# Three edits to the last mixture-of-experts layer of a two-layer transformer: finer waits, a later place for the second biases, and a last layer norm shared out anew

**Profiler page.** How to read it: one execution, slowest core, us unless ns; L and a number is a source line. 1 busy time by engine, 2 the same in 40 slices (tenths; PEclk the granted TensorE clock), 3 DMA queues, 4 the chain that set the end, 5 groups by cost and what they waited for, 6 DMA issues and landing times.

```text
span 509.1 us, 11530 instructions
## 1 busy us (share of the span) xinstructions
PE 471.6 (93%) x4065; PEld 354.7 (70%) x4065; DVE 379.5 (75%) x980; ACT 395.3 (78%) x768; POOL 297.0 (58%) x244
## 2 busy tenths in 40 slices
PE   6568999999999999999999999998789888999993
PEld 5346777777777777777777777795567665767773
DVE  4857667776776776776776777768978789899987
ACT  4798898998998998998998899934645658787771
POOL 3586675787888787887788888832720002241102
PEclk9699999999999999999999999998999999999998
DMA  6579999999999999999799999992000003343211
GB/s 162 159 134 193 204 199 188 189 203 192 177 224 221 208 195 224 183 209 199 170 191 186 161 189 181 184 182 84 2 2 0 2 1 84 84 105 84 43 22 44
DMA packets 252793, 72.06 MB, mean 142 GB/s; under 512 B 234320, under 2 KB 251584, under 8 KB 252736
## 3 DMA queue, kind: packets, MB, share of 16 engines
q1 hardware_dynamic: 250832, 70.67, 70.2%
q10 hardware_dynamic: 1904, 0.66, 0.5%
HBM read 12.58 MB, written 0.52 MB: 26 GB/s over the span
## 4 chain that ended last, share of the span: by engine, by line
PE 65%; DVE 10%; ACT 3%; issue 3%; POOL 1%; DVEq 0%; ACTq 0%; POOLq 0%
PE ps L1304 19%; PE ps L1322 7%; PE ps L1324 7%; PE ps L1323 7%; PE ps L1575 2%; PE ps L1577 2%; PE ps L1576 2%; PE ps L1560 2%; PE ps L1562 2%; PE ps L1561 2%; PE ps L1232 2%; PE ps L1522 1%; PE ps L1342 1%; DVE mid L1145 1%; PE ps L1344 1%
## 5 line engine op out<-in xcount | busy, mean ns | idle before, releaser
L428 POOL TENSOR_TENSOR phl<-probs,phl 128x768 f16<-128x768 f32 x128 | 210.1, 1643 | 64.3 <-ACT phl L590 63.6
L882 DVE TENSOR_REDUCE neg_max<-ps 128x1 f32<-128x768 f32 x128 | 121.7, 951 | 42.9 <-PE ps L1304 42.8
L582 ACT ACTIVATE probs<-ps,neg_max 128x768 f32<-128x768 f32 x128 | 115.6, 903 | 7.4 <-DVE neg_max L882 2.4
L1304 PE MATMUL ps<-kv,qkh 128*128 128x512 f16 (+1 forms) x512 | 105.5, 329 | 7.3 <-ACT qkh L576 4.2
L590 ACT CAST phl<-probs 128x768 f16<-128x768 f32 x128 | 106.5, 832 | 3.8
L1322 PE MATMUL ps<-ptT,kv 128*128 128x256 f16 x384 | 104.7, 273 | 0.0
L1324 PE MATMUL ps<-ptT,kv 128*128 128x256 f16 x384 | 104.7, 273 | 0.0
L1323 PE MATMUL ps<-ptT,kv 128*128 128x256 f16 x384 | 104.7, 273 | 0.0
L1304 PEld LDWEIGHTS ps<-kv,qkh 128*128 128x128 f16 x512 | 46.8, 98 | 28.7 <-ACT qkh L576 7.3
L1304 PE MATMUL ps<-kv,qkl 128*128 128x512 f16 (+1 forms) x256 | 63.2, 329 | 0.0
L423 POOL TENSOR_TENSOR rstd<-var_e,minus_half 128x4 f32<-128x4 f32 (+2 forms) x14 | 14.5, 1034 | 76.0 <-DVE var_e L812 65.0
(11 more groups left out here) (199 smaller groups left out, 957.8 us busy)
## 6 DMA issues: line engine op xcount, KB each, us to landing
ptT<-phl SPq DMA_TRANSPOSE x128, 3.5
w_in_sb<-in_L_ffn_w_in SPq DMA_DIRECT2D x16, 128.0 KB, 2.8
mid<-in_L_ffn_w_out SPq DMA_DIRECT2D x16, 128.0 KB, 2.7
w1n<-in_L_ffn_w SPq DMA_DIRECT2D x6, 256.0 KB, 3.1
w2n<-in_L_ffn_w SPq DMA_DIRECT2D x6, 256.0 KB, 3.3
w<-in_L_xattn_Wkv SPq DMA_DIRECT2D x1, 896.0 KB, 5.9
ctx_sb<-in_ctx SPq DMA_DIRECT2D x3, 256.0 KB, 7.6
w1n<-in_L_ffn_w SPq DMA_DIRECT2D x4, 128.0 KB, 2.7
```

What stands on the lines that cost most here:

```text
L428: pool.tensor_tensor(lo, probs[:, j, :], hi, ALU.subtract).then_inc(probs_low_ready, 1)
L582: nc.scalar.activation(probs[:, j, :], S_PS[j][:, 0:NK], ACT.Exp, bias=neg_max[:, j:j + 1], accum_out=den[:, 2 * (n % 8) + j, :]).then_inc ...
L882: nc.vector.tensor_reduce(neg_max[:, j:j + 1], S_PS[j][:, 0:NK], op=ALU.max, axis=AX.X, negate=True).then_inc(max_ready, 1)
L1304: last = mm(S_PS[j][:, lo:hi], w[:, n % 2, q], keys[:, b, lo:hi], start=start, stop=w is qkl, skip_group_check=True)
```

**Starting point.**

- median of 3 executions: 513.48 us (511.82 to 514.76)
- the profiled execution's own time, and its span: 510.9 us, 509.1 us
- mean granted TensorE clock over the span: 0.984
- TensorE busy over the span: 471.6 us (93%)
- VectorE, ScalarE, GpSimd busy: 379.5, 395.3, 297.0 us
- store of tiles 0 to 3 (256 KB): issued by ScalarE at, landing: 505.24 us, 2.2 us later
- stores of tiles 4 to 7 (two of 128 KB): landing after issue: 1.8 us
- GpSimd, minus mean times rstd, 4 columns (L435): 0.198 us
- VectorE, four gated additions of a half (L1154), from 426.76 us: 1.12 us
- from one downward product's start to the next, 485 to 487 us: about 0.055 us
- scalings by ScalarE of tiles 0 to 3 (L781), from 501.89 us: 1.27 us

**Task.**

```python
x = x + ffn(layernorm(x))          # ffn, with hidden = layernorm(x):
for e in range(8):
    cw  = sum(where(topk_idx == e, topk_w, 0))      # 0 for tokens that did not choose e
    y   = gelu(hidden @ w1[e].T + b1[e]) @ w2[e].T + b2[e]
    out = out + y * cw[:, None]
out = layernorm(out + hidden) * ln_w + ln_b
```

**Patch.** There are three edits. `down` waits for each low part `hl` of its half ahead of the products that use it, in place of one wait for all four. `gates_b2` moves behind the next stage of products on TensorE, and its addition on VectorE moves accordingly. For tiles 0 to 3 of the last norm, VectorE's centring is left out; GpSimd makes `shift` = -mean * rstd, ScalarE computes acc4 * rstd + shift, and GpSimd multiplies by the norm's weight and then adds `xb` (the residual with the norm's bias); GpSimd's reciprocal root for tiles 6 and 7 now stands between its multiplication and its addition.

```diff
@@ -229,7 +229,8 @@
         gatesT_made, gatesT_ready, gates_b2_made, gates_b2_added = sems("gatesT_made gatesT_ready gates_b2_made gates_b2_added")
 
         xb_ready, out_centred, out_ready = sems("xb_ready out_centred out_ready")
-        out_first_scaled, out_first_ready = sems("out_first_scaled out_first_ready")
+        out_minus_mean_ready, out_shift_ready = sems("out_minus_mean_ready out_shift_ready")
+        out_first_scaled, out_first_weighted, out_first_ready = sems("out_first_scaled out_first_weighted out_first_ready")
 
         def load(eng, dst, src, s):
             eng.dma_start(dst, src).then_inc(s, 16)
@@ -524,14 +525,20 @@
                     pool.tensor_tensor(xb[:, :, :], x_cur[:, :, :], rows1[:, 3, :].unsqueeze(1).broadcast_to([P, NT, D]),
                                        ALU.add).then_inc(xb_ready, 1)
             rsqrt_half(0, norm_var_ready, 5, norm_rstd_ready)
-            for q in range(2):
-                pool.wait_ge(norm_var_ready, 6 + q)
-                v = slice(4 + 2 * q, 6 + 2 * q)
-                rsqrt(rstd[:, v], var_e[:, v], norm_rstd_ready)
-                if q == 0:
-                    pool.wait_ge(out_first_scaled, 4)
-                    pool.wait_ge(xb_ready, 1)
-                    pool.tensor_tensor(acc4[:, 0:4, :], acc4[:, 0:4, :], xb[:, 0:4, :], ALU.add).then_inc(out_first_ready, 1)
+            pool.tensor_scalar(minus_mean[:, 0:4], mv[:, 0:4, 0], -1.0, None, ALU.mult).then_inc(out_minus_mean_ready, 1)
+            pool.wait_ge(norm_rstd_ready, 5)
+            pool.wait_ge(out_minus_mean_ready, 1)
+            pool.tensor_tensor(shift[:, 0:4], minus_mean[:, 0:4], rstd[:, 0:4], ALU.mult).then_inc(out_shift_ready, 1)
+            pool.wait_ge(norm_var_ready, 6)
+            rsqrt(rstd[:, 4:6], var_e[:, 4:6], norm_rstd_ready)
+            pool.wait_ge(out_first_scaled, 4)
+            pool.tensor_tensor(acc4[:, 0:4, :], acc4[:, 0:4, :], rows1[:, 2, :].unsqueeze(1).broadcast_to([P, 4, D]),
+                               ALU.mult).then_inc(out_first_weighted, 1)
+            pool.wait_ge(norm_var_ready, 7)
+            rsqrt(rstd[:, 6:8], var_e[:, 6:8], norm_rstd_ready)
+            pool.wait_ge(out_first_weighted, 1)
+            pool.wait_ge(xb_ready, 1)
+            pool.tensor_tensor(acc4[:, 0:4, :], acc4[:, 0:4, :], xb[:, 0:4, :], ALU.add).then_inc(out_first_ready, 1)
 
 
         @block.scalar
@@ -775,10 +782,10 @@
             for e in range(E):
                 expert(e, e % 2)
 
-            act.wait_ge(norm_rstd_ready, 5)
+            act.wait_ge(out_shift_ready, 1)
             for t in range(4):
-                act.wait_ge(out_centred, t + 1)
-                nc.scalar.activation(acc4[:, t, :], acc4[:, t, :], ACT.Copy, scale=rstd[:, t:t + 1]).then_inc(out_first_scaled, 1)
+                nc.scalar.activation(acc4[:, t, :], acc4[:, t, :], ACT.Identity, bias=shift[:, t:t + 1],
+                                     scale=rstd[:, t:t + 1]).then_inc(out_first_scaled, 1)
             act.wait_ge(out_first_ready, 1)
             load(act, out_v[:, 0:4, :], acc4[:, 0:4, :], out_first_stored)
 
@@ -1173,12 +1180,12 @@
                     route(1, bank(7, 0, NT * E).rearrange("p (t e) -> p t e", t=NT))
                 else:
                     add_expert(e - 1, 1, static)
+                low_hidden(e, 1, static)
                 if static and s == 1:
                     add_b2(0)
-                low_hidden(e, 1, static)
+                add_expert(e, 0, static and s == 0)
                 if static and s == 1:
                     add_b2(1)
-                add_expert(e, 0, static and s == 0)
 
             half_variances(1, LN_EPS, norm_var_ready)
             low_hidden(0, 0, True, (0,))
@@ -1204,7 +1211,7 @@
 
                 dve.wait_ge(norm_rstd_ready, count)
                 for t in range(lo, hi):
-                    dve.wait_ge(out_centred, t + 1)
+                    dve.wait_ge(out_centred, t - 3)
                     nc.vector.scalar_tensor_tensor(acc4[:, t, :], acc4[:, t, :], rstd[:, t:t + 1], xb[:, t, :],
                                                    ALU.mult, ALU.add).then_inc(out_ready, 1)
 
@@ -1212,7 +1219,6 @@
             for t in range(4):
                 last_stats(t)
             half_variances(0, LN2_EPS, norm_var_ready)
-            centre(0, 4)
             for q in (0, 2):
                 add_expert(E - 1, 1, False, (q, q + 1))
                 last_stats(4 + q)
@@ -1565,13 +1571,14 @@
 
                 if c == 0:
                     pe.wait_ge(expert_w2T_landed[s], 16 * (e // 2 + 1))
-                pe.wait_ge(units_low_ready, e * 8 + (4 * c + 4))
                 for q in range(4):
                     if q % 2 == 0 and not (static and e == 0 and c == 0):
                         pe.wait_ge(expert_added, e * 8 + (4 * c + q - 2))
                     o, tok = bank(4 + q // 2, (q % 2) * D, (q % 2 + 1) * D), slice(q * P, q * P + P)
                     for f in range(FT):
                         w = slice(f * D, f * D + D)
+                        if q == 0:
+                            pe.wait_ge(units_low_ready, e * 8 + (4 * c + f + 1))
                         mm(o, hh[:, c, f, tok], w2Th[:, s, w], start=f == 0, stop=False)
                         mm(o, hh[:, c, f, tok], w2Tl[:, s, w], start=False, stop=False)
                         last = mm(o, hl[:, c, f, tok], w2Th[:, s, w], start=False, stop=f == FT - 1)
@@ -1592,12 +1599,12 @@
                     pe.wait_ge(b2_loaded, 16 * NT)
                     transpose(ps[0:NT * E, 7, 0:P], gates[:, :, :].rearrange("p t e -> p (t e)")).then_inc(gatesT_made, 1)
                 down(e - 1, 1 - s, 1, first)
+                up(e, s, 1)
                 if first:
                     gates_b2(0)
-                up(e, s, 1)
+                down(e, s, 0, first)
                 if first:
                     gates_b2(1)
-                down(e, s, 0, first)
 
             def expert_0():
 
```

**Forecast.** The prediction took TensorE to be almost gapless through the last layer, with the last norm's stores setting the end. Second biases 0.7 us and last norm 0.7 us gave 1.4 us: 513.48 + 1.4, about 514.9 us, range 512.6 to 517.2.

**After the run.** The edit cost 0.83% of the run time.

The changed kernel takes 516.32 us (median of 12 runs, 515.1 to 517.83) where the kernel before takes 511.82 us (12 runs): ratio 1.0083, 95% interval 1.0069 to 1.0097. The profiled execution has a span of 513.2 us, against 509.1 before.

A forecast was written before the change was run, and what follows sets the result against it.

The forecast's parts named there:

- the class that was called likeliest: Whole kernel: time within 0.5% of the kernel before, chance 0.75; faster by over 0.5% had 0.07, slower 0.18.
- the three terms: Whole kernel: finer waits change nothing, second biases cost 0.7 us, the last norm moves the end by about 0.7 us.
- the second biases: TensorE before expert 2: the second product needs the first bias addition, so expert 2 begins about 434.1 against 433.41, 0.7 us later.
- the end of the first bias addition: VectorE, behind the low parts of expert 1's second half: put at about 432.3 us.
- The wait for the transposed gates: TensorE: the 0.99 us wait goes, since the upward products now run there.
- The last norm: End of kernel: the first half's store becomes the last, moving the end about 0.7 us, from 509.1 to 509.8.
- the store of the first half: Last norm: its addition ends about 507.1 us, where the store was issued at 505.24; with 2.2 us to land, it becomes last.
- VectorE's end: Last norm: VectorE loses 1.13 us of centring but, with the last root 0.3 us earlier, ends only 0.3 us earlier.
- The finer waits: TensorE's downward products: no change, since they wait first for a bank freed after all four low parts are ready.
- The strongest way to slower: TensorE's short products: each of 48 added waits costs some 50 ns, adding 2.5 us, giving 517.4 us; rated low.

**Why the prediction was right in direction and too small.**

The forecast was 1.4 us slower, 514.9 us, with three chances in four for a change within 0.5%. The measured time is 516.32 us, 0.83% slower: inside the range given, 512.6 to 517.2, but outside the class that was called likeliest; slower by over 0.5% had a chance of 0.18. That the time lies in the range is in part luck. The forecast stood on 513.48 us, the median of three executions, where twelve gave 511.82; the measured change, 4.5 us where 1.4 were forecast, would have made 518.0 us from 513.48. Two of the three terms were too small.

**The main cause: the second biases.** With their products and additions alone put back where they were, the kernel took 512.92 us, 3.4 us less than with the whole change, and the trace from expert 0 to the last gated additions had its old length to 0.01 us, where the whole change made it 2.74 us longer. The forecast had a part of the mechanism and gave it 0.7 us: TensorE would have to wait until both bias additions, now behind the low parts (the float16 remainders of the hidden units, made by VectorE) of expert 1, had emptied PSUM bank 7, which later experts use as well, and expert 2 would begin 0.7 us later. Two steps failed.

- The start of expert 2 came 1.47 us later (434.88 us in place of 433.41). The forecast put the end of the first bias addition at 432.3 us; it was 432.85, because VectorE's last two low parts, which stand ahead of it, took 2.26 us in place of 1.50. GpSimd's pass over the weights of expert 3 ran beside them, from 430.29 us: ScalarE, sooner done with expert 1, had handed it these weights at 430.21 us in place of 432.26. In the kernel before the pass ran beside the bias addition and the gated additions, which have one operand in PSUM and were not longer than usual:

```profile
430.96 1.50 DVE L1145 TENSOR_TENSOR mid<-ptT,mid 128x512 f16<-128x512 f32 x2
...
432.34 1.16 POOL L515 TENSOR_TENSOR wparts<-w1n,wparts 128x512 f16<-128x512 f32 x1 [8.77 <-ACT wparts L639]
```

  No run moved this pass alone, so its part is read from the traces. Another 0.25 us went into handing over, for which the forecast's sum had nothing: the second product began 0.15 us after the first addition, and expert 2 0.06 us after the second. The four gated additions that stand ahead of the second addition cost nothing; they ended at 434.02 us, the product at 434.09.
- The forecast had no term for the clock. TensorE stood still for 1.63 us, made one pair of float32 products, and stood still for 0.78 us; the granted clock fell to 0.50 and stayed there for about 3 us, so that the first products of expert 2 started 0.43 us apart in place of 0.22. With the two waits filled with products that nobody reads, expert 2 started just as late, but the clock stayed at 1.00 and the time was 514.73 us, 1.6 us less; in the trace the clock is worth 1.39 us. So the later start and the lower clock have about equal parts. The Trainium skill's page "TensorE: Matmul & The Clock Gate", section "What's actually happening", names two states of the clock, 1.2 GHz (cold) and 2.4 GHz (warm); the trace agrees, with 0.50 and 1.00 in full stretches and values between them only where a stretch holds a change.

The wait for the transposed gates (0.99 us) did go, as forecast. It had cost the kernel before no more than itself: the clock stayed at 1.00 after it.

**The last norm.** The forecast was 0.7 us: VectorE would end 0.3 us earlier, but the store of the first half would become the last. With the last norm alone put back the kernel took 515.03 us, 1.3 us less, and the stretch after the last gated additions was 10.87 us, as before, where the changed kernel has 12.25. So this term was half of what it measured. The late store was there: it was issued 9.21 us after the last gated additions began, where it had been 7.03, and it landed 2.2 us later. With the 0.4 us from the last landing to the end of the span, it alone would have cost about 0.95 us, an estimate from these rows. But it was not the last. VectorE's own last store was issued 0.41 us after it, and that sets the end.

The step that failed is VectorE's end: forecast 0.3 us earlier, it came about 1.0 us later, measured from the last gated additions. One centring took 1.39 us and one scaling 1.34, in place of 0.34, each while a pass of GpSimd over four tiles ran. The late root on GpSimd was not the reason: with the root put ahead of the multiplication the time was 516.45 us and the scalings took 3.21 us. With both passes left out the kernel took 513.75 us, and every one of these operations took about 0.34 us again; that run also takes the late store away, so the part of the hold in the 1.36 us, about 0.4, is an estimate. The Trainium skill's page "SBUF — State Buffer", section "Who interferes with whom", says that a VectorE instruction with two SBUF inputs contends with a GpSimd instruction that reads SBUF, and that the one that comes second is blocked until the first ends; the trace agrees, with 1392 ns against 343. In the kernel before, GpSimd's one pass (503.96 to 505.22 us) met the gated additions (expert outputs times gates), which read PSUM, and the statistics, which read one tile; only a small operation of VectorE was caught at its end (0.33 us in place of 0.17).

Operations with one SBUF operand were caught too: that small one, and a float32 to float16 cast. In both kernels one cast took 1.20 us, beside a pass of GpSimd (from 422.41 to 423.57 us in the kernel before), where the next took 0.42; in the kernel before:

```profile
422.65 1.20 DVE L1141 CAST mid<-ptT 128x512 f16<-128x512 f32 x1 [0.20 <-ACT ptT L753]
...
425.10 0.42 DVE L1141 CAST mid<-ptT 128x512 f16<-128x512 f32 x1
```

Nor does every GpSimd instruction hold VectorE: beside a root over 4 columns that lasted 1.05 us (from 500.81 us in the kernel before), four centrings took their usual 1.13 us.

**The finer waits.** The forecast was no effect, because the downward products wait first for a bank that VectorE frees only after all low parts. That held: with the one wait put back the kernel took 516.04 us, 0.3 us from the changed one and inside the interval. The strongest way to slower that was named, 48 waits that hold up the short products, did not happen. The change came out slower than forecast because expert 2 began 1.47 us later in place of 0.7, and because of the clock and the held VectorE; the last two were not named.

The sum in the traces: 1.47 us for the later start, 1.27 us more by the last gated additions (the clock; 1.39 us in the run with filled waits) and 1.36 us in the last norm make 4.1 us, the difference of the two spans.

**What to carry to other kernels.**

An addition that frees a bank for TensorE is priced by what TensorE does afterwards as well as by the wait: two waits of 1.63 and 0.78 us, close together, cost 1.4 us as a later start and as much again as a lower clock. Before a pass is given to GpSimd, look at which VectorE operations will run beside it, and count those with two SBUF operands as held until the pass ends. Here a cast with one SBUF operand was held too, while the statistics and the operations with one operand in PSUM went on as usual. Then look which store lands last. And when work is moved earlier on one engine, look again at what the other engines then run at that moment: here the weights' pass of GpSimd moved 2 us forward and met operations that it had missed before.

**What was not expected of the hardware.**

- The clock fell after two short waits, though the wait of 0.99 us at 425 us in the kernel before, and others of 0.5 to 0.8 us, had left it at 1.00. Where in the neighbourhood it falls differs: in the changed kernel's profile it fell in the second wait, and with the one wait put back the first product of expert 2 still took 0.39 us and a later one 0.63. In all five profiles that have both waits it fell in the second or within 1 us after it, and in none of the three that have not. Which of the two waits is needed for it was not tried.
- Scaling on ScalarE with a bias for each row took 1.65 us for four tiles, where scaling without one took 1.27.
